# Linear attention's first group prepared inside the mixture of experts, with stacked and masked tiles moved

**Profiler page.** How to read it: one execution, slowest core, us unless ns; L and a number is a source line. 1 busy time by engine, 2 the same in 40 slices (tenths; PEclk the granted TensorE clock), 3 DMA queues, 4 the chain that set the end, 5 groups by cost and what they waited for, 6 DMA issues and landing times. The chain is left out here.

```text
span 608.2 us, 16527 instructions
## 1 busy us (share of the span) xinstructions
PE 502.3 (83%) x5874; PEld 288.7 (47%) x5874; DVE 471.0 (77%) x1283; ACT 398.5 (66%) x949; POOL 350.0 (58%) x508
## 2 busy tenths in 40 slices
PE   3778888888785888998989885877788767999996
PEld 1445555555562543443434333555555544555553
DVE  4577878888656739889797975899999988677663
ACT  3335787787858547897978775767666753565551
POOL 6754656666545718788887893677776763100100
PEclk9965999999966779999999986999999977999999
DMA  7365322333001000000000003333333200000001
GB/s 207 82 141 161 80 51 57 89 91 75 5 1 39 1 1 1 1 2 1 2 0 2 0 2 86 88 89 88 86 78 72 68 25 2 18 17 26 26 17 36
DMA packets 30301, 29.07 MB, mean 48 GB/s; under 512 B 4312, under 2 KB 26768, under 8 KB 30240
## 3 DMA queue, kind: packets, MB, share of 16 engines
q1 hardware_dynamic: 28272, 25.84, 16.9%
q0 software_dynamic: 1104, 2.23, 1.6%
q10 hardware_dynamic: 864, 0.20, 0.2%
HBM read 9.11 MB, written 2.10 MB: 18 GB/s over the span
## 5 line engine op out<-in xcount | busy, mean ns | idle before, releaser
L798 POOL TENSOR_SCALAR_AFFINE_SELECT Eq<-Eq 128x512 f32<-128x512 f32 x128 | 81.5, 660 | 69.9 <-ACT Eq L490 69.7
L490 ACT ACTIVATE Eq<-PB 128x512 f32<-128x512 f32 x128 | 69.6, 600 | 31.8 <-PE PB L1430 31.7
L723 POOL TENSOR_TENSOR rstd<-veps,halfneg 128x4 f32<-128x4 f32 x33 | 34.0, 1029 | 78.2 <-DVE veps L897 76.1
L984 DVE TENSOR_REDUCE rowmax<-PA 128x4 f32<-128x512 f32 x86 | 57.1, 685 | 24.7 <-PE PA L1421 14.6
L562 ACT ACTIVATE Eq<-PO,G 128x128 f32<-128x128 f32 x256 | 69.3, 394 | 8.2 <-PE PO L1601 8.2
L829 POOL TENSOR_TENSOR Eq<-Eq 128x512 f32<-128x512 f32 x48 | 59.9, 1272 | 7.0 <-ACT Eq L562 6.6
L369 ACT ACTIVATE xn<-X,shift,rstd 128x128 f32<-128x128 f32 (+1 forms) x132 | 54.3, 487 | 10.9 <-POOL shift L725 10.6
L1463 PE MATMUL PO<-Eq,Vpad 128*32 128x128 f32 x1024 | 48.4, 305 | 10.3 <-ACT Oraw L475 8.7
L1133 DVE SCALAR_TENSOR_TENSOR X<-PA,G,X 128x128 f32<-128x128 f32 x160 | 43.2, 341 | 10.1 <-PE PA L1601 9.9
L1133 DVE SCALAR_TENSOR_TENSOR X<-PB,G,X 128x128 f32<-128x128 f32 x160 | 43.0, 339 | 0.9 <-PE PB L1601 0.4
L984 DVE TENSOR_REDUCE rowmax<-PO 128x4 f32<-128x512 f32 x42 | 28.8, 685 | 10.7 <-PE PA L1421 10.6
(11 more groups left out here) (325 smaller groups left out, 1511.2 us busy)
## 6 DMA issues: line engine op xcount, KB each, us to landing
Kst<-KS SPq DMA_DIRECT2D x64, 128.0 KB, 2.7
Qst<-QS SPq DMA_DIRECT2D x64, 128.0 KB, 2.7
ctxg<-in_ctxT SPq DMA_DIRECT2D x17, 256.0 KB, 2.9
out_x<-X SPq DMA_DIRECT2D x8, 256.0 KB, 2.3
We<-in_We POOLq DMA_DIRECT2D x1, 1280.0 KB, 10.1
X<-in_x SPq DMA_DIRECT2D x2, 256.0 KB, 4.3
Qst<-mT SPq DMA_DIRECT2D x32, 8.0 KB
k<-in_k POOLq DMA_DIRECT2D x1, 256.0 KB, 4.5
```

The source lines that it names most:

```text
L490: nc.scalar.activation(Eq[c % NE][:, :, :].rearrange("s q t -> s (q t)"), PB[c % 2][:, :], ACT.Exp)\
L723: g_.tensor_tensor(rstd[:, :], veps[:, :], halfneg[:, :], ALU.pow).then_inc(S["ln_pow"], 1)
L798: g_.affine_select(out=Eq[c % NE][:, :, :], in_=Eq[c % NE][:, :, :], compare_op=ALU.is_ge, fill=0.0, base=0, pattern=[[0, QUADS], [1, T]], ...
L984: v.reduce_max(rowmax[:, b, i, :], PA[c % 3][:, :].rearrange("t (q s) -> t q s", q=QUADS), AX.X)\
```

**Old kernel.**

| what | before |
| --- | --- |
| median of 3 runs | 611.87 us (611.79 to 613.13) |
| the profiled execution, its own time | 610.1 us |
| its span in the trace | 608.2 us |
| PE, DVE, ACT, POOL busy | 502.3, 471.0, 398.5, 350.0 us |
| mean granted clock of TensorE | 0.923 of full speed |

**Reference program.**

```python
x = x + tanh(g_xattn[0]) * softmax_attention(layernorm(x), ctx)   # 16 heads of 8, causal
x = x + tanh(g_ffn[0])   * mixture(layernorm(x))                  # 20 experts, top 2 by a gelu gate
x = x + tanh(g_xattn[1]) * linear_attention(layernorm(x), ctx)    # below
x = x + tanh(g_ffn[1])   * mlp(layernorm(x))                      # weights of +1 and -1, 512 wide

# linear_attention, per head, f(z) = elu(z) + 1
Q, K, V = f(q @ Wq + bq), f(ctx @ Wk + bk), ctx @ Wv + bv
S_t = sum over s <= t of K_s V_s ;  Z_t = sum over s <= t of K_s
out_t = (Q_t . S_t) / (Q_t . Z_t + 1e-6) ; out @ Wo + bo
```

**Patch.** The preparation of group 0 is taken out of the schedule of linear attention, except on the queue that issues the DMAs, and its steps are placed inside `mix_group`. The layer norm of group 0 moves from mixture group 7 to group 5, the transposition to group 6, and the projections and splits to group 7. The layer norm of group 1 moves into mixture group 7. The key sums and denominators of group 0 move behind the first pair of scores of group 0, and the transposition of group 1 moves from behind the first pair to behind the second. The stacked tiles of linear attention and of the MLP swap their numbers, since `Kst0` and `Qst0` still hold parts of the mixture's operands. The tiles for masked scores come in another order, with finer waits on the mixture's last sums.

```diff
-        E4 = [tile[:, :, :] for tile in Eq] + [Oraw[:, k, :].rearrange("s (i t) -> s i t", i=PLACES) for k in range(2)]
+        E4 = [Eq[k][:, :, :] for k in (2, 3, 4, 5, 0, 1)] + [Oraw[:, k, :].rearrange("s (i t) -> s i t", i=PLACES) for k in range(2)]
...
-            body(0, None, 0, None)
             body(1, 0, 1, None)
...
-                    stack(Kst, KS[u], u, q)
+                    stack(Kst, KS[u], 1 - u, q)
...
-                    stack(Qst, QS[u], u, q)
-
+                    stack(Qst, QS[u], 1 - u, q)
+
+            linear_group(0, None, 0, None)
```

ScalarE, `mix_group`:

```diff
                 scaled_products(g, 0)
                 if g + 1 < GROUPS:
                     inputs_high(g + 1)
+                if g == GROUPS - 2:
+                    linear_t(0, 1)
...
-                if g + 1 == GROUPS:
+                if g == GROUPS - 3:
                     ln_norm(0, LN3, "t2_ps", GROUPS)
+                if g == GROUPS - 1:
+                    ln_norm(1, LN3 + 1, "t3_ps", 1)
                 scaled_products(g, 2)
+                if g == GROUPS - 1:
+                    lin_queries_max(0, 0, None)
...
                 scaled_products(g, 3)
+                if g == GROUPS - 1:
+                    lin_queries_exp(0, 0, None)
+                    lin_values_high(0, 0, None)
                 scaled_products(g, 4)
...
+                if g == GROUPS - 1:
+                    lin_q_hi(0, 0, None)
+                    lin_k_exp(0, 0, None)
+                    lin_place_keys(0, 0, None)
```

GpSimd, `mix_group` (`lin_phi_q` before the adds of round 4, `lin_phi_k` behind them), and VectorE, `mix_group` and `linear_group`:

```diff
                 for k in range(1, EQUADS):
+                    if g == GROUPS - 1 and k == 4:
+                        lin_phi_q(0, 0, None)
...
+                if g == GROUPS - 1:
+                    lin_phi_k(0, 0, None)
...
+                        if g == GROUPS - 1:
+                            dve.wait_ge(S["x2_ready"], 2)
+                            ln_stats(1, LN3 + 1)
...
+                    if g == GROUPS - 1 and k == 2:
+                        lin_queries_min(0, 0, None)
+                    if g == GROUPS - 1 and k == 3:
+                        lin_values_low(0, 0, None)
...
+                if g == GROUPS - 1:
+                    lin_keys_biased(0, 0, None)
+                    lin_keys_min(0, 0, None)
+                    lin_queries_low(0, 0, None)
...
                     if g is not None:
                         weigh(p)
+                    if known(g, 1) and p == 0:
+                        denominators(0, 0)
```

TensorE, `mix_group` and `linear_group`:

```diff
+                if g == GROUPS - 2:
+                    pe.wait_ge(S["normed"], LN3 + 1)
+                    pe.wait_ge(S["hid_ready"], len(BATCHES))
+                    pe.wait_ge(S["y_mixed"], mixed(g - 1, 1) + 1)
+                    transposes(M0, xn, "t3_ps")
                 for_scalar(g, 0)
...
                 for_vector(g, 1)
...
+                if g == GROUPS - 1:
+                    lin_queries(0, 0, None)
                 for_scalar(g, 1)
...
                 for_vector(g, 3)
+                if g == GROUPS - 1:
+                    lin_values(0, 0, None)
...
                 for_scalar(g, 3)
+                if g == GROUPS - 1:
+                    lin_keys(0, 0, None)
                 for_vector(g, 4)
...
-                if g is None:
-                    queries_values()
-                    keys()
-                    key_sums()
-                    return
                 for p in range(8):
                     scores(p)
...
-                    if p == 0 and n is not None:
-                        next_transposed()
+                    if known(g, 1) and p == 0:
+                        lin_key_sums(0, 0, None)
+                    if p == (1 if known(g, 1) else 0) and n is not None:
+                        lin_next_transposed(n, u, t)
```

More of the change, by code:

```diff
@@ L173, in build @@
         iotaI = sb("iotaI", [T, E], I32); rank = sb("rank", [T, E])
-        xh, xl = Qst[0][:, 0, :], Qst[0][:, 1, :]
-        u0h, u0l, u1h, u1l = (tile[:, :, :] for tile in Kst + Qst[1:2])
+        xh, xl = Qst[1][:, 0, :], Qst[1][:, 1, :]
+        u0h, u0l, u1h, u1l = (tile[:, :, :] for tile in (Kst[1], Kst[0], Kst[2], Qst[0]))
         M0, M1, PA0, PA1, PB0, PB1, PO0, PO1 = (bank(n) for n in ("M0", "M1", "PA0", "PA1", "PB0", "PB1", "PO0", "PO1"))
@@ L587, in mix_group @@
                     gates_by_expert(batch)
[L588 to L594, removed]
-            def linear_group(n, g, u, t):
[L597 to L638, removed]
@@ new lines, in mix_group, with lin_q_hi, lin_k_exp @@
+                if g == GROUPS - 1:
+                    lin_q_hi(0, 0, None)
+                    lin_k_exp(0, 0, None)
+                    lin_place_keys(0, 0, None)
+            def lin_q_hi(n, u, t):
+                act.wait_ge(S["q3_phi"], n + 1)
+                nc.scalar.activation(QS[u][:, 0:3:2, :], phiQ[u][:, :].unsqueeze(1).broadcast_to([128, 2, W]), ACT.Copy,
+                                     scale=SCALE1).then_inc(S["q3_hi"], 1)
+            def lin_k_exp(n, u, t):
+                act.wait_ge(S["k3_min"], n + 1)
+                if not known(n, 1):
+                    act.wait_ge(S["k3_phi"], n)
+                nc.scalar.activation(zmax["k"], ksum[:, :, :].rearrange("t b d -> t (b d)"), ACT.Relu)\
+                  .then_inc(S["k3_max"], 1)
+                nc.scalar.activation(zexp["k"], zmin["k"], ACT.Exp).then_inc(S["k3_exp"], 1)
@@ new lines, in lin_place_keys @@
+            def lin_place_keys(n, u, t):
+                act.wait_ge(S["k3_phi"], n + 1)
+                if known(n, 2):
+                    act.wait_ge(S["vclear"], n + 1)
+                else:
+                    act.wait_ge(S["p4_pv"], n * 16 - 16)
+                vout = Vpad[u][:, :, :, :].rearrange("t b h c -> t b (h c)")
+                for i in range(PLACES):
+                    at = 40 * i
+                    last = nc.scalar.copy(
+                        vout[:, :, 0:4 * D].rearrange("t b (q e) -> t b q e", e=D)[:, :, :, at:at + HD],
+                        phiK[:, :, :].rearrange("t b (q e) -> t b q e", e=32)[:, :, :, 8 * i:8 * i + HD])
+                last.then_inc(S["k3_ready"], 1)
@@ new lines, in lin_queries_max, with lin_values_high @@
+            def lin_queries_max(n, u, t):
+                act.wait_ge(S["q3_min"], n + 1)
+                if not known(n, 1):
+                    act.wait_ge(S["q3_phi"], n)
+                nc.scalar.activation(zmax["q"], M1[:, :], ACT.Relu, bias=cols[:, 3:4]).then_inc(S["q3_max"], 1)
+            def lin_values_high(n, u, t):
+                act.wait_ge(S["v3_ps"], n + 1)
+                parts_read(1 - u, STACKED4 if t is None else t * PER_QUAD + (STACKED4 + PER_QUAD))
+                nc.scalar.activation(KS[u][:, 0:2, :], M0[:, :].unsqueeze(1).broadcast_to([128, 2, W]),
+                                     ACT.Identity, bias=cols[:, 4:5]).then_inc(S["v3_hi"], 1)
@@ L640, in linear_group, with lin_queries_exp @@
+            def lin_queries_exp(n, u, t):
+                nc.scalar.activation(zexp["q"], zmin["q"], ACT.Exp).then_inc(S["q3_exp"], 1)
+            def linear_group(n, g, u, t):
                 for p in range(8):
@@ L645, in linear_group @@
                             act.wait_ge(S["p4_pv"], g * 16 + (c + 1 - NE4))
+                        if known(g, 1) and c == 1:
+                            act.wait_ge(S["mix_add"], 8 * GROUPS - 2)
+                        if known(g, 1) and c == 5:
+                            act.wait_ge(S["mix_add"], 8 * GROUPS)
+                        if known(g, 1) and c == 7:
+                            act.wait_ge(S["x2_ready"], GROUPS)
                         nc.scalar.copy(E4[c % NE4].rearrange("s i t -> s (i t)"), RING[c % 4][:, :])\
@@ L654, in linear_group @@
                     if p == 1:
-                        queries_max()
-                        values_high()
+                        lin_queries_max(n, u, t)
+                        lin_values_high(n, u, t)
                     if p == 2:
-                        queries_exp()
+                        lin_queries_exp(n, u, t)
                     if p == 3:
-                        q_hi()
+                        lin_q_hi(n, u, t)
                     if p == 4:
-                        k_exp()
+                        lin_k_exp(n, u, t)
                     if p == 6:
-                        place_keys()
+                        lin_place_keys(n, u, t)
                     if p == 7:
                         ln_norm(n + 1, n + (LN3 + 1), "t3_ps", n + 1)
+            gate_gelu(1)
+            normalised_out(GROUPS - 1)
+            for g in range(GROUPS):
+                mix_group(g)
             attention_schedule(act, linear_group)
@@ L821, in mix_group @@
                     power(g + (LN2 + 3))
-                if g + 1 == GROUPS:
+                if g == GROUPS - 3:
                     power(LN3)
+                if g == GROUPS - 1:
+                    power(LN3 + 1)
                 for k in range(1, EQUADS):
+                    if g == GROUPS - 1 and k == 4:
```

(157 more changed lines are left out.)

36 lines of the change are left out of this document (1 added, 35 removed).

**Outcome.** The edit cost 1.0% of the run time.

| what | before | after |
| --- | --- | --- |
| median | 611.83 us (610.09 to 613.13, 4 runs) | 617.81 us (614.59 to 619.38, 4 runs) |
| ratio | | 1.0105, 95% interval 1.0071 to 1.014 |
| the profiled execution, its own time | 610.1 us | 616.52 us |
| its span | 608.2 us | 614.6 us |
| mean granted clock | 0.923 | 0.925 |

What follows compares the result with a forecast made beforehand. It took VectorE to bound the last mixture group and linear attention. First scores 3.0 us earlier shrink to about 0.2 us at group 1's queries; with about 1 us from the clock it stated 1.4 us: 610.5 us, range 607.2 to 613.2.

Steps and rivals of the forecast that it cites:

- last two terms: Behind the first scores: group 1's queries start about 0.2 us earlier, and a recovered clock could give about 1 us.
- the list of what the change adds to the mixture: Mixture group 7: five of group 0's splits on VectorE at 0.69 us each, plus 1.3 us of waits.
- The splits on VectorE: Group 7: five splits and waits put the queries' last split at about 365.8, 3.0 us earlier than 368.81.
- The waits that had been put at 1.3 us: Group 7: VectorE and ScalarE each wait for the other in program order, estimated at 1.3 us.
- What is given back behind the first scores: Before group 1's queries: 2.08 us of key sums and about 0.7 more; a recovered clock could return about 1 us.
- The way to the other side: Group 7: ScalarE waits for VectorE's minimum, mixture grows 2 to 3 us; with key sums, about 614.0 us; slower 0.17.

**Why the prediction was wrong.**

It forecast 610.5 us (607.2 to 613.2) and a gain of 1.4 us; the kernel took 617.81 us. (Its last two terms, 0.2 us and about 1 us, add to 1.2 us and not 1.4; that slip decides nothing.)

**The main cause.** In two places the change orders TensorE's in-order queue so that it waits, or is late for what follows. The larger loss is at the start of linear attention: group 0's key sums stand behind the first pair of scores and group 1's transposition behind the second. Put alone into the kernel before, this order makes it slower by 1.0064 (1.0034 to 1.0095), about 3.9 us; undone in the change, the ratio falls from 1.0105 (1.0071 to 1.014) to 1.0016 (0.998 to 1.0051), 5.4 us. The smaller loss is at the head of mixture group 6, where the transposition of group 0's input waits for a gelu. That wait alone in the kernel before costs 1.0044 (1.0019 to 1.0069), about 2.7 us. With both undone the kernel took 609.07 us, ratio 0.998 (0.995 to 1.0009), although it keeps the rest of the change, the preparation in group 7 and the other tiles.

**Two steps failed.** The prediction put nothing for a wait of TensorE in mixture group 6. And it priced the order behind the first scores at 2.8 us less about 1 us that the clock would give back, so 1.8 us, where the runs show 3.9 us with that order alone and 5.4 us with it undone. In one profile each, before and after, the balance (gains with a plus) is -5.0 us from mixture group 5 to group 7, where nothing had been put, +2.4 in place of +3.0 up to the first scores, -2.9 in place of -2.8 up to group 1's queries, and -1.5 in place of about +1 behind them: 7.1 us lost.

**The first of them: the list of what the change adds to the mixture.** The prediction counted five splits on VectorE and 1.3 us of waits in group 7, and nothing in group 6. It left out the line that makes TensorE wait there for the last gelu. TensorE sat idle for 2.36 us, the products for ScalarE stood behind it, and the stretch from mixture group 5's weighted bias to group 7's transposed gates grew from 28.03 to 33.06 us. With the transposition moved behind the gate logits, which need the same gelu, it is 29.17 us: 3.9 of the 5.0 us belong to the place.

**The splits on VectorE: right.** The last split of the queries was to end at 365.8 us. It ended at 371.51; taken back by the 5.28 us by which group 7 had come later (its gates are transposed at 349.77, before at 344.49), that is 366.2. The waits that had been put at 1.3 us are in the trace too: VectorE stood still for 1.86 us until ScalarE had split the values. From the last split the stacking took 5.02 us to the first scores, before 4.83. From group 7's transposed gates to the first scores the time fell by 2.4 us, where 3.0 were forecast.

**What is given back behind the first scores: right in size, wrong in what follows.** This is the second step that failed. The delay was put at 2.08 us of key sums and about 0.7 us for the rest; measured, group 1's queries moved from 2.33 to 5.25 us behind the first scores, 2.92 us. But the prediction then let the clock recover earlier and give back about 1 us. It did the opposite: group 1's queries still took 2.07 us, the third pair of scores 0.61 us against 0.40, and from group 1's queries to group 2's key sums the kernel needed 29.06 us against 27.56. Eight kernels were profiled, the two and six variants of them: in all four with group 1's transposition behind the second pair the third pair takes 0.61 us, in all four with it behind the first pair 0.39 to 0.40. The longer stretch behind it is not due to that order alone: the kernel with both undone (28.04 us) and the kernel before with the wait alone (30.64 us) meet a second fall of the clock there as well.

The Trainium skill (TensorE: Matmul & The Clock Gate, Part 1) says that "the default state is throttled, and activity releases the throttle". The trace agrees as far as it goes: the granted clock of the kernel after was 0.50 (1.2 GHz) from 371 to 378 us, where TensorE was busy for 1.47 of 7 us.

**The way to the other side: right in direction, half right in cause.** As the way to a slower kernel, at 614.0 us, the prediction named ScalarE waiting in group 7 for VectorE's minimum, together with the key sums in the chain. ScalarE did wait, 1.07 us. But the kernel with both orders undone keeps that wait (1.07 us again) and is not slower, so it is not the cause. The key sums behind the first scores belong to what the runs bear out.

**What stays open.** In the change with group 0's key sums put back alone, and group 1's transposition left late, the ratio was 1.0073 (1.0044 to 1.0103); with both of these put back it was 1.0016 (0.998 to 1.0051). The transposition put back alone was not run. The direct delay of 2.92 us is shown; how the loss divides between the two halves, and how much of it is the clock, is not.

**What to carry to other kernels.**

When work moves ahead into another stage, read every wait that comes with it and look at what stands behind it on the same in-order queue: a transposition placed ahead of products that did not need it held them up for 2.36 us. Work that was free because its engine waited for a transfer (here the key sums during the stacking) becomes a cost when it is put behind that transfer. Two short steps that covered each other's hand-over (a transposition and the next scores) are better left together: parted, they left TensorE idle for 0.68 us here. Price the order before and after the moved work, not only the work.

**What the runs showed of the hardware.**

Nearly the same idle time of TensorE at the head of group 6 had different effects. In the change 2.36 us were followed by matmuls of 0.63 us, at a granted clock of 0.50, and so were 2.35 and 2.36 us in the two other kernels that keep the transposition there; in the kernel before with the wait alone 2.32 us were followed by matmuls of 0.38 us throughout. In the change eight matmuls start 0.42 us apart (332.22 to 335.19) in place of 0.215, about 1.5 us in all. That is most of the difference between what the wait alone cost from group 5's bias to group 7's gates (2.2 us) and what the place of the transposition cost in the change (3.9 us). Why the clock fell in three profiles and not in the fourth the traces do not show; one thing that differs is the transposition, which comes first behind the idle time in the three and is absent in the fourth, and no run parts the two.

A low clock can also come far behind the edit. In six of the eight profiles, all but that of the kernel before and that of the change with key sums and group 1's transposition put back, the granted clock falls to 0.50 a second time, some 14 to 18 us behind the first scores. These two take 27.56 and 27.73 us from group 1's queries to group 2's key sums, the six 28.04 to 30.64. The shortest of the six is the kernel with both undone, whose clock (the third figure from the end: 0.83 on average, 0.50 from 386 to 389 us) falls in this window:

```profile
380.00:390.00 10.00, 7.76 (x124) 4.71 (x124) 8.95 (x22) 7.04 (x16) 7.98 (x16) 0.83 0.54 131
```

The longest is the kernel before with the wait alone: 0.57 from 390 to 400 us in its profiled execution, and 30.64 us. A single profile can mislead by 3 us here; 26 runs of the kernel before lay between 608.39 and 615.3 us.
